# Rounded and rest parts for the first products of two top-1 feed-forwards

### Which function is being tuned?

```python
scores = softmax(mean(x, axis=1) @ Wg.T)
sel = top_k(scores, 1)
h = gelu(einsum('bth,ehf->betf', x, W1) + b1)      # 192 -> 768
y = einsum('betf,efh->beth', h, W2) + b2           # 768 -> 192
out = sum over e of y * scores * one_hot(sel)
```

### What was edited?

In both top-1 feed-forwards each float32 operand of the first products is split into a rounded part (type fp32r) and the rest. The 192 channels are laid out as 128 and 64; the host gives the last 64 rows of the first matrix twice, so that it fills 128 partitions twice over, and a transfer of a half brings 2 x 128 rows of 384 columns. Per chunk of hidden features there are five fp32r products in place of two float32 ones: rounded x rounded, rounded x rest and rest x rounded of the first 128 channels, and two for the last 64, whose token parts (rounded above, rest below) share the 128 partitions. ScalarE makes the rounded tokens and the rounded first matrix of image 0, VectorE the other rounded matrices and all rests, chunk by chunk. The first matrices' later loads wait for their rests rather than for Gelu. The second matrix of image 0 is asked for by ScalarE's queue, the others by SyncE's. The sums over tokens for the gate are made by TensorE, ahead of the transposes, instead of by VectorE. The loops over images are unrolled, the low-rank sums of stage 0 are interleaved with the tokens' rests, and there are fewer `keep_busy` products.

```diff
@@ -233,10 +233,9 @@
             for n in range(2):
                 pe.matmul(ps[0:HC, 6 + k, D * n:D * (n + 1)], self.fac_u[:, HC * k:HC * (k + 1)], self.fac_mid[:, n, :],
                           start=True, stop=True).then_inc(self.lowrank_ps, 1)
-        keep_busy(self.net, pe, AMONG_LOW_RANK, bank=0)
-        pe.wait_ge(self.added, 8)
-
-    def low_rank_sums(self, dve):
+        pe.wait_ge(self.added, 4)
+
+    def low_rank_sums(self, dve, between):
         ps, done = self.net.psum, self.lowrank_ps
         dve.wait_ge(self.loaded, DMA * len(self.third))
         for k in range(2):
@@ -247,6 +246,7 @@
         dve.wait_ge(done, 6)
         for n in range(2):
             dve.tensor_copy(self.fac_mid[:, n, :], ps[0:16, 5, D * n:D * (n + 1)]).then_inc(self.l3_mid, 1)
+        between()
         for k in range(2):
...
@@ -292,13 +292,13 @@
 
 BETWEEN_QUARTERS = 4, 6, 3
 AFTER_NORM = 3
-BEFORE_GATE = 7
+BEFORE_GATE = 2
 BEFORE_COUNT = 14
 BEFORE_ROUNDS = 9
 BEFORE_MARKS = 17
 BEFORE_EXPERT = 8
 BEFORE_WEIGHTS = 27
-AMONG_LOW_RANK = 4
+AMONG_LOW_RANK = 2
 BEHIND_OUTPUT = 7
 BEFORE_SPECTRUM = 14
 BEHIND_EXPERTS = 37, 40
...
         tag = f"ln{n}"
-        self.net, self.which, self.gate, self.split = net, n % 2, gate, split
+        self.net, self.which, self.gate, self.split, self.sums = net, n % 2, gate, split, sums
...
+    def sum_tokens(self, pe, q):
+
+        net = self.net
+        for half in range(2):
+            for k in range(2):
+                ins = pe.matmul(net.psum[0:HC, 7, IMGS * half + q:IMGS * half + q + 1],
+                                net.x_norm[:, 2 * q + k, HC * half:HC * (half + 1)], net.ones[:, 0:1],
+                                start=(k == 0), stop=(k == 1))
+        ins.then_inc(self.summed, 1)
 
...
             norm.normalise(dve, 3)
-            if mean is not None:
-                for q in range(PAIRS_OF_TILES - 1):
-                    dve.wait_ge(norm.x_chan_ready, 2 * q + 2)
-                    sum_of_image(net, dve, mean, q)
...
-            def load_first(i, b):
-                e = sp.value_load(pick[0:1, bass.ds(i, 1)], min_val=0, max_val=E_TOP1 - 1)
+            chosen = []
+
+            def load_first(i):
+                b = i % 2
+                e = sp.value_load(pick[0:1, i:i + 1], min_val=0, max_val=E_TOP1 - 1)
+                chosen.append(e)
                 for half in range(2):
-                    columns = slice(FF // 2 * half, FF // 2 * (half + 1))
-                    sp.dma_start(net.w1[0:HC, b, :, columns], w1_d[bass.ds(e, 1)].rearrange(
-                        "e (k p) f -> p (e k) f", p=HC)[:, :, columns]).then_inc(half_loaded[half][b], DMA)
-                sp.dma_start(net.b1[:, b, :], b1_d[bass.ds(e, 1)].rearrange("e p k -> p (e k)")).then_inc(first_loaded[b], DMA)
-                return e
-
-            def load_second(e, b):
+                    columns = slice(P * HALF * half, P * HALF * (half + 1))
+                    sp.dma_start(net.w1[:, b, :, columns], w1_d[bass.ds(e, 1)].rearrange(
+                        "e k p f -> p (e k) f")[:, :, columns]).then_inc(half_loaded[half][b], DMA)
+
+            def load_bias(i):
+                sp.dma_start(net.b1[:, i % 2, :], b1_d[bass.ds(chosen[i], 1)].rearrange("e p k -> p (e k)")).then_inc(b1_loaded[i % 2], DMA)
+
+            def load_second(i):
+                e, b = chosen[i], i % 2
                 sp.dma_start(net.w2[:, b, :, :], w2_d[bass.ds(e, 1)].rearrange("e (k p) f -> p (e k) f", p=P)).then_inc(second_loaded[b], DMA)
                 sp.dma_start(net.b2[:, b, :], b2_d[bass.ds(e, 1)].to_broadcast([P, D])).then_inc(second_loaded[b], DMA)
 
             def store(i):
 
-                sp.dma_start(out.rearrange("(i t p) c -> i p t c", i=IMGS, p=P)[bass.ds(i, 1)].rearrange("i p t c -> p (i t) c"),
-                             net.x_res[:, bass.ds(2 * i, 2), :]).then_inc(stored, DMA)
-
-            chosen = [load_first(b, b) for b in range(2)]
-            for b in range(2):
-                load_second(chosen[b], b)
-            with sp.Fori(1, IMGS // 2) as j:
-                for b in range(2):
-
-                    sp.wait_ge(hidden_sb, START + j * (2 * FCH) + (b - 1) * FCH)
-                    e = load_first(2 * j + b, b)
-                    sp.wait_ge(y_added, START + 2 * j + (b - 1))
-                    load_second(e, b)
-                    if out is not None:
-                        store(2 * j + (b - 2))
+                sp.dma_start(out.rearrange("(i t p) c -> i p t c", i=IMGS, p=P)[i], net.x_res[:, 2 * i:2 * i + 2, :]).then_inc(stored, DMA)
+
+            for i in range(2):
+                load_first(i)
+                load_bias(i)
+            load_second(1)
+            for i in range(2, IMGS):
+                sp.wait_ge(w1_low, (i - 1) * FCH)
+                load_first(i)
+            for i in range(2, IMGS):
+                sp.wait_ge(hidden_sb, (i - 1) * FCH)
+                load_bias(i)
+                sp.wait_ge(y_added, i - 1)
+                load_second(i)
+                if out is not None:
+                    store(i - 2)
...
@@ -1666,42 +1692,42 @@
                 prep.low_rank_products(pe)
             else:
                 keep_busy(net, pe, BEFORE_WEIGHTS)
-            pe.sem_inc(y_ps, START)
             pe.wait_ge(diff_ready, 1)
 
-            def hidden_products(i, b):
-
-                if not isinstance(i, int) or i >= 1:
-                    pe.wait_ge(hidden_sb, START + (i - 1) * FCH)
+            def hidden_products(i):
+
+                b = i % 2
+                need(pe, hidden_sb, (i - 1) * FCH)
+                pe.wait_ge(x_low, i + 1)
+                x = x_parts[:, :, tokens_of(i)]
                 for fc in range(FCH):
-                    if fc % (FCH // 2) == 0:
-                        pe.wait_ge(half_loaded[fc // (FCH // 2)][b], (i - b) * (DMA // 2) + DMA)
-                    for k in range(2):
-                        ins = pe.matmul(ps[:, 3 * b + fc // 2, IMG_TOK * (fc % 2):IMG_TOK * (fc % 2 + 1)],
-                                        net.w1[0:HC, b, k, P * fc:P * (fc + 1)],
-                                        net.x_chan[:, k, bass.ds(i * IMG_TOK, IMG_TOK)],
-                                        start=(k == 0), stop=(k == 1))
-                    ins.then_inc(hidden_ps, 1)
-
-            def output_products(i, b):
-                pe.wait_ge(hidden_sb, START + i * FCH + FCH)
-                pe.wait_ge(y_added, START + (i - b))
-                pe.wait_ge(second_loaded[b], (i - b) * DMA + 2 * DMA)
+                    pe.wait_ge(w1_low, i * FCH + (fc + 1))
+                    w = w1_parts(fc)
+                    out_ps = ps[:, 3 * b + fc // 2, IMG_TOK * (fc % 2):IMG_TOK * (fc % 2 + 1)]
+                    pe.matmul(out_ps, w[:, 0, :], x[:, 0, :], start=True, stop=False)
+                    pe.matmul(out_ps, w[:, 0, :], x[:, 1, :], start=False, stop=False)
+                    pe.matmul(out_ps, w[:, 1, :], x[:, 0, :], start=False, stop=False)
+                    pe.matmul(out_ps, w[:, 2, :], x[:, 2, :], start=False, stop=False)
+                    pe.matmul(out_ps, w[:, 3, :], x[:, 2, :], start=False, stop=True).then_inc(hidden_ps, 1)
+
+            def output_products(i):
+                b = i % 2
+                pe.wait_ge(hidden_sb, (i + 1) * FCH)
+                need(pe, y_added, i - 1)
+                if prep and i == 0:
+                    pe.wait_ge(prep.added, 8)
+                pe.wait_ge(second_loaded[b], (i // 2 + 1) * 2 * DMA)
                 for c in range(2):
                     for fc in range(FCH):
                         ins = pe.matmul(ps[:, 6 + b, D * c:D * (c + 1)], net.hidden[:, b, fc, P * c:P * (c + 1)],
                                         net.w2[:, b, fc, :], start=(fc == 0), stop=(fc == FCH - 1))
                 ins.then_inc(y_ps, 1)
 
-
-            hidden_products(0, 0)
-            with pe.Fori(0, IMGS // 2 - 1) as j:
-                for b in range(2):
-                    hidden_products(2 * j + (b + 1), 1 - b)
-                    output_products(2 * j + b, b)
-            hidden_products(IMGS - 1, 1)
-            output_products(IMGS - 2, 0)
-            output_products(IMGS - 1, 1)
...
         def _(act):
             act.wait_ge(diff_ready, 1)
             act.activation(expd[:, :, :], logits[:, :, :], ACT.Exp).then_inc(exp_ready, 1)
-            act.sem_inc(hidden_sb, START)
-            with act.Fori(0, IMGS // 2) as j:
-                for b in range(2):
-                    act.wait_ge(first_loaded[b], j * DMA + DMA)
-                    act.wait_ge(y_ps, START + j * 2)
-                    for fc in range(FCH):
-                        act.wait_ge(hidden_ps, j * (2 * FCH) + (FCH * b + fc // 2 * 2 + 2))
-                        act.activation(net.hidden[:, b, fc, 0:IMG_TOK],
-                                       ps[:, 3 * b + fc // 2, IMG_TOK * (fc % 2):IMG_TOK * (fc % 2 + 1)],
```

(148 more changed lines are left out.)

28 lines of the change are left out of this document (18 added, 10 removed).

### What does the profiler show before the change?

The page is one execution under the profiler, slowest core; times in us unless marked ns, Lnnn a source line. Parts: engine busy times, 40 slices in busy tenths (PEclk is TensorE's granted clock), DMA queues, the critical chain, the costliest instruction groups (busy, mean ns, idle before and its releaser), DMA issues. The chain is left out here.

```text
span 731.2 us, 13197 instructions
## 1 busy us (share of the span) xinstructions
PE 672.3 (92%) x4458; PEld 583.9 (80%) x4458; DVE 368.6 (50%) x953; ACT 275.3 (38%) x561; POOL 208.6 (29%) x220
## 2 busy tenths in 40 slices
PE   4998999999989999989789998999999879899997
PEld 2455879878968999966678797999998658687996
DVE  6764530263463433447677576334435477685301
ACT  4311322351133454225355531344441534455313
POOL 2855000040000344420362204454342206430000
PEclk9989879999989999999899999999999998999999
DMA  3702153160071665227988116496743479750452
GB/s 102 167 8 56 26 140 99 44 160 1 1 194 53 169 178 132 26 51 180 231 245 160 22 53 203 131 224 161 183 80 69 92 199 221 208 113 1 101 155 71
DMA packets 91883, 86.10 MB, mean 118 GB/s; under 512 B 21473, under 2 KB 81397, under 8 KB 91817
## 3 DMA queue, kind: packets, MB, share of 16 engines
q1 hardware_dynamic: 80296, 69.83, 37.0%
q0 software_dynamic: 10240, 14.64, 10.3%
q10 hardware_dynamic: 1296, 0.98, 0.6%
HBM read 60.95 MB, written 24.60 MB: 117 GB/s over the span
## 5 line engine op out<-in xcount | busy, mean ns | idle before, releaser
L2423 POOL DMA_INDIRECT sum_scratch<-area,f_row_index x48 | 73.8, 1538 | 166.5 <-DVE area L2346 145.3
L2097 PE MATMUL psum<-w,area 128*112 128x192 f32 (+1 forms) x576 | 96.2, 326 | 0.0
L2097 PEld LDWEIGHTS psum<-w,area 128*112 128x112 f32 (+1 forms) x576 | 93.5, 183 | 0.0
L290 PE MATMUL psum<-ident 128*128 128x128 f32 x598 | 79.7, 291 | 4.4 <-PEq L156 1.7
L290 PEld LDWEIGHTS psum<-ident 128*128 128x128 f32 x598 | 75.3, 205 | 6.8 <-issue 6.7
L861 DVE TENSOR_REDUCE neg_max<-psum 128x2 f32<-128x512 f32 x96 | 63.7, 687 | 22.6 <-PE psum L760 21.9
L2204 DVE TENSOR_TENSOR q_parts<-w,q_parts 128x1536 fp32r<-128x1536 f32 x16 | 28.1, 1757 | 78.9 <-ACT q_parts L2134 78.9
L760 PE MATMUL psum<-k_parts,q_parts 128*128 128x256 f32 x192 | 45.0, 327 | 15.3 <-DMA k_parts<-k_scratch 14.6
L910 POOL TENSOR_TENSOR shift<-ident,neg_max 128x256 fp32r<-128x256 f32 x48 | 33.8, 705 | 66.2 <-DVE neg_max L861 56.0
L760 PEld LDWEIGHTS psum<-k_parts,q_parts 128*128 128x128 f32 x192 | 31.4, 207 | 26.7 <-issue 21.5
L772 PE MATMUL psum<-q_parts,k_parts 128*128 128x256 f32 x192 | 50.2, 292 | 0.0
(11 more groups left out here) (278 smaller groups left out, 1376.5 us busy)
## 6 DMA issues: line engine op xcount, KB each, us to landing
w<-in_f_w_dram SPq DMA_DIRECT2D x24, 576.0 KB, 4.4
w<-in_f_w_dram SPq DMA_DIRECT2D x16, 384.0 KB, 5.1
w<-in_f_w_dram SPq DMA_DIRECT2D x32, 192.0 KB, 5.5
q_parts<-q_scratch SPq DMA_DIRECT2D x32, 192.0 KB, 3.6
w<-in_f_w_dram SPq DMA_DIRECT2D x16, 288.0 KB, 4.0
q_scratch<-area SPq DMA_DIRECT2D x18, 192.0 KB, 2.6
q_parts<-q_scratch SPq DMA_DIRECT2D x32, 96.0 KB, 3.0
k_parts<-k_scratch SPq DMA_DIRECT2D x42, 64.0 KB, 3.4
```

What stands on the lines that cost most here:

```text
L290: pe.matmul(net.psum[:, bank, 0:P], net.ident[:, :], net.ident[:, :], start=True, stop=True)
L2097: ins = pe.matmul(out, x.hidden[:, fc, R * c:R * (c + 1)], net.w2[:, b, fc, :], start=(fc == 0), stop=(fc == FCH - 1))
L2423: pool.indirect_dma_start(net.sum_dram[:, :], bass.IndirectOffsetOnAxis(ap=row_index[0:size, b, c:c + 1], axis=0), x.y[0:size, b, c, :], N ...
```

### What were the times without the change?

| | us |
|---|---|
| median of 3 runs | 730.92 (729.53 to 732.88) |
| profiled execution | 733.0 |
| its span | 731.2 |
| TensorE busy | 672.3 (92%) |
| VectorE busy | 368.6 (50%) |
| ScalarE busy | 275.3 (38%) |
| first feed-forward, first to last matmul of its products | 103.8 to 142.4 |
| last feed-forward, first to last matmul of its products | 689.9 to 726.5 |

### What was expected?

The prediction took TensorE's work in order to bound the kernel where the change acts. Gains of 8 + 5 + 1.8, about 15 us off 730.9, gave 716 us, range 709 to 724.

### What happened to the run time?

Faster: a run takes 1.2% less time than it did.

| | before | after |
|---|---|---|
| median | 731.9 us (729.53 to 733.74, 4 runs) | 723.0 us (721.13 to 729.88, 4 runs) |
| ratio to before | | 0.9879, 95% interval 0.9839 to 0.9919 |
| span of the profiled run | 731.2 | 721.5 |
| TensorE busy | 672.3 | 657.8 |
| VectorE busy | 368.6 | 395.5 |

The change makes the kernel 1.2% faster, about 9 us. The prediction said 716 us, 709 to 724. In two of the runs listed under the experiments one execution each was in the chip's slow state; the medians and ratios given there leave it out.

What follows compares the result with a forecast made beforehand.

Steps and rivals of the forecast that it cites:

- The sum of 15 us: Whole kernel: 8 us in the first feed-forward, 5 in the last and 1.8 for the gates, about 15 us off 730.9.
- 1.9 us an image: First products of both feed-forwards: 3.4 us an image in place of 5.35, at most 15 us over four images of two feed-forwards.
- The estimate of 0.115 us for a product: TensorE's first products: a rounded product of 256 columns every 0.115 us, 3.4 us an image.
- First feed-forward: First feed-forward: TensorE's start, behind the low-rank sums at a clock of 0.82, stays unmoved; 8 us gained.
- Last feed-forward: Last feed-forward: transfers nearly fill the DMA engines, first matrix a third larger, first product 1.3 us later; 5 us gained.
- image 2 wait for its weights: Last feed-forward: image 2 waits for its weights, counted within the 5 us gain there.
- The gates' 0.9 us each: Gate of each feed-forward: earlier sums by TensorE spare a reduction of about 0.7 us and some warming products, 0.9 us each.
- The way to the other side: Both feed-forwards: serial steps at low clock, 10 us or more an image for 9.1, kernel 737 us; slower given 0.06.

### Why was the prediction right, and what was wrong in its sum?

Direction and range were right: 723.0 us in 709 to 724, forecast 716. The range held by 1 us, and that is in part luck: a second set of runs of the same kernel had a median of 724.7, outside it. The sum of 15 us (14.8) was too large by two thirds; the change brought 8.9 us.

The main cause of the gain is the pace of the first products (192 to 768 channels). Before, an image's twelve float32 products kept TensorE for 5.18 us; as thirty products of rounded parts they take 3.6 us at 120 ns each. With all of the change in place but float32 products over 128 rows, the kernel took 731.8 us, a ratio of 0.9996 to the kernel before; with parts it takes 723.0. Cut at marks that the profiles share, the parts are worth 5.7 us in the first feed-forward and 3.2 in the last, 8.9 in all; that this equals the gain of the whole change is chance, since the rest of the change moved several parts by 1 to 2 us each way.

The forecast counted 1.9 us an image for this, 15 in all; it was 1.6 (9.09 to 7.50 us from one image to the next), 12.7 over the eight images. The estimate of 0.115 us for a product was near; it came from a row of another stage with 384 columns in 0.17 us. The rest is in the 5.35 us that it took for before: that is a row's length to the end of its last record, and the next product starts 0.17 us sooner.

The Trainium skill, "FP8 and Floating Point Precision", section "TensorE Precision Notes", says that a true float32 product makes four passes through the array. The trace roughly agrees: 432 ns (5.18 / 12) for a float32 product of 256 columns, 3.6 times the 120 ns for one of rounded parts; it shows two records for such a product, not four.

By terms of the forecast:

- First feed-forward, forecast 8 us and 0.9 for its gate: 8.0 measured (53.18 to 45.18 us). The forecast's 8 was more than four images at its own 1.9 us. The first product, which it expected unmoved, came 1.3 us earlier (10.03 us behind the stretch's start for 11.34, 1.1 of it from an earlier gate), and from there on TensorE gained 6.7 us, close to four times 1.6.
- Last feed-forward, forecast 5 us and 0.9: 3.6 measured (49.65 to 46.03). The first product came 0.2 us earlier behind the stretch's start; counted from the pick of the expert it was 0.9 us late, where 1.3 was forecast. From there on the pace was worth 6.4 us, and 3.4 were left. What the forecast did not see is that image 0's second products would wait 2.8 us, for bias rows of 96 KB that ScalarE's queue had asked for and that landed 10.4 us later. With the second matrix and its bias asked for by SyncE again, that stretch took 43.75 us and not 46.03; with the bias rows taken out of TensorE's wait it took 43.82. The same changed kernel took 45.65 us in a second profile, so this cost 1.9 to 2.3 us. Whether it is the second queue or the order of the requests was not separated. The forecast had image 2 wait for its weights: this wait came into view once the bias rows were out of the way (0.7 us with them waited for apart) and in the second profile of the changed kernel (1.0 us). The third more bytes of the first matrix cost 0.7 to 1.1 us at most: with as many bytes as before the stretch took 44.92.
- The norms (the normalisation and transposes ahead of each feed-forward), not in the sum at all: this is the step that failed. The forecast counted the gate's sums by TensorE only as a gain of 0.9 us a gate, since a reduction leaves VectorE. But they were put ahead of the transposes in an engine whose order was already full, the warming products of `keep_busy` included: a quarter of the norm repeats every 2.42 us with them and every 2.15 without, and the first and the last quarter, where no wait stood beside the warming products, lose 0.7 and 0.6 us. The norms grew by 1.92 and 1.91 us. With nothing but the sums added to the kernel before, they grew by 1.86 and 1.85, and the kernel took 0.35% longer (0.09 to 0.61%).
- The gates' 0.9 us each: the expert is picked 2.79 us behind the feed-forward's start, 3.90 before, so 1.1 us earlier. But with the warming products put back it was picked at 3.90 again, and the two stretches grew by only 0.3 and 0.2 us (0.6 against the second profile). So the gain comes with the warming products taken out ahead of the gate, not with the sums alone, and little of it reaches the end. Where 1.8 us were counted as gained, sums and fewer warming products together bring 0.5 to 0.9 and cost 3.8.

Together: -8.0 - 3.6 + 3.8 = -7.8 us in the stretches that the change touches, 7 less than the sum; over half of the shortfall is the norms' 3.8. The rest of the measured 8.9 us, and of the 9.7 us between the two spans, lies in stages that it does not touch, where two profiles of the same changed kernel differ by 4.7 us.

The way to the other side, load, rounding, subtraction and product in series in every image at a low clock, did not come. They are in series for image 0, and for image 2 they made TensorE wait 1.0 us at most. VectorE's rounding takes 0.29 us and its rest 0.42 a chunk, inside TensorE's 7.5 us an image. The clock was low at the first feed-forward as it had been before (0.79 for 0.82), and with the warming products put back the full clock came 1.7 us behind the first product instead of 3.7, and saved nothing.

### What carries over to other kernels?

An engine that runs fillers is not an engine with room: look in the timeline how much of a wait is left beside the fillers (0.17 us here) before work is moved to it, and take fillers away when work comes, but not so many that the clock falls (one in place of six between the quarters of the last norm let it fall, three did not). The length of a merged row runs to the end of its last record; what an engine can gain is read from start to start (5.18 us here, not 5.35). A wait for a matrix and a bias together is a wait for the later one; give a small late transfer its own semaphore and let the engine that needs it wait. Where runs of one kernel differ by 5 us in stages that nobody touched, cut the profiles at marks that all versions share, and judge an edit of 2 us by its stretch; a second profile of the same kernel says how far a stretch can be trusted (0.4 us in the last feed-forward here, with the wait for the bias rows at 1.4 us and 2.8).

### What did the runs show of the hardware?

- Float32 products over 128 and over 64 rows in turn (two records each) took 312 ns a record of 256 columns; all over 128 rows they took 223. That is 2.16 us more an image (7.50 for 5.34), 196 ns for each of the eleven changes of the number of rows among its records. The Trainium skill, "TensorEngine Tiling (Array Packing)", section "Key Properties", says that a change of the tiling mode drains TensorE. The trace agrees in sign, with 196 ns a change as its price; that 128 and 64 rows are two such modes, and that the drain is the cause, no run shows. To fill the rows with zeros was cheaper here than to leave them out.
- A product that moves one column over 96 columns of weights took 78 ns a record (eight in 0.62 us), where a record of a warming product, with 128 columns over 128, took 116 (54 in 6.27 us).
- In the run with 128 and 64 rows in turn TensorE shows no idle time in the first feed-forward and stayed at 1.2 GHz (0.50) from 100 to 130 us, while the last feed-forward of the same kernel, entered at 2.4 GHz, kept it through the same products. Why the same products hold one level or the other stays open. Busy time by stretch of that run (the third number from the end is the granted clock):

```profile
110.00:120.00 10.00, 10.00 (x19) 4.28 (x18) 0.00 (x0) 1.68 (x4) 0.00 (x0) 0.50 0.18 53
120.00:130.00 10.00, 10.00 (x18) 4.21 (x18) 0.00 (x0) 1.68 (x4) 0.00 (x0) 0.50 0.07 27
...
720.00:730.00 10.00, 10.00 (x45) 6.86 (x44) 1.18 (x2) 1.68 (x4) 0.00 (x0) 1.00 0.34 109
```
